# Three half events of gate and up at the end of the Wo block, and another order of units and events in the first group

## The chip, the cores and the metric

The kernel runs on one core of one Trainium2 chip. The metric is the device time of one execution in microseconds; lower is better. The kernel before takes 2827.48 us (median of three runs, 2826.17 to 2828.43).

## What is computed

One transformer block over 2048 rows of 1024 features, float32 in and out:

```python
x = x + _layernorm(_L0_attn_ref(_layernorm(x), Wq, Wk, Wv, Wo))
x = x + _layernorm(_L0_ffn_ref(_layernorm(x), gate_codes, gate_scales, ...))
```

Attention has 16 heads of 64, rotary embedding and a causal mask. The feed-forward part, with 2752 inner features, has weights that are stored as 4-bit codes with a scale for every 64 inputs:

```python
vals = NF4[codes].reshape(out_dim, in_dim // BLOCK, BLOCK)
W = (vals * scales[:, :, None]).reshape(out_dim, in_dim)
gate = x @ Wg.T; up = x @ Wu.T
y = (silu(gate) * up) @ Wd.T
```

## The kernel before

Every float32 operand of a product is split into a high and a low fp16 half, and a product is three matmuls (high x high, high x low, low x high).

The program is a row of blocks, each with one instruction stream for each engine; all engines leave a block together. Two blocks matter here.

**The Wo block** (L1269 to L1435) multiplies the attention output by Wo, adds the input, and normalizes twice, tile by tile of 128 rows, 16 tiles. TensorE (L1311) does for step n: transposes of tile n+1 into `tp4` (L1328), 48 products of tile n into `ap4` (L1319), transposes of tile n-2 of the normalized rows into `tp5` (L1349). ScalarE (L1367) and VectorE (L1401) turn `tp5` into the high and low halves of `xnT`, the operand of everything behind. The steps 14 to 17 end the block: no product is left, and the transposes of tiles 14 and 15 wait for VectorE's chain. SP loads the first gate and up weights, which are ready as fp16 halves in memory, into `wgu_first` early in this block (L1298).

**The group block** (L1531 onward) does the feed-forward part in 11 groups g of 256 inner features.

- An **event** e (0 to 7) is gate and up for one chunk of 512 rows (e // 2) and one half of the group's features (e % 2): 24 products of gate, then 24 of up, into two banks of `gp` (L1609). A **half event** is one of the two. ScalarE applies silu (L1705), VectorE multiplies by up (L1800), ScalarE and VectorE make the high half (L1683) and the low half (L1784) for the down products. `gp` holds two events: event e+2 waits (`s_it`) until L1800 has read event e.
- **down(c)** multiplies chunk c by the down weights: 8 output tiles d of 6 products each into four banks of `yp` (L1630); VectorE **adds** each to `y_rows` (L1762). Tile d+4 waits for the add of tile d (`s_add`). The tiles 0 and 1 of down(0) also wait for the group's down weights (`s_wlo`): tile 0 for units 0 and 2, tile 1 for units 1 and 3.
- A **unit** r (0 to 11) turns 128 x 512 codes into weights: ScalarE makes the codes float (L503) and eight straight lines of them (L496), VectorE joins the lines (L519, L525, L536), multiplies by the scales (L539), ScalarE and VectorE make the high (L1671) and low half (L543). Units 0 to 3 are the group's own down weights, 4 to 7 the next group's gate, 8 to 11 its up. SP loads codes and scales of a unit as a buffer comes free (L485, L488).
- ScalarE and VectorE follow one list (`group_events`, L1484): ("DQ", r) is a unit, ("EV", e) an event, ("ADD", c, r) the eight adds of down(c) woven into the eight steps of unit r. The halves of an item are made inside the item that follows it (`high`, `low`). The list before is DQ 0, EV 0, DQ 1, EV 1, DQ 2, EV 2, DQ 3, EV 3, ADD 0 with unit 4, DQ 5, EV 4, DQ 6, EV 5, ADD 1 with unit 7, DQ 8, EV 6, DQ 9, EV 7, ADD 2 with unit 10, ADD 3 with unit 11. TensorE does events 0 to 3, down(0), events 4 and 5, down(1), events 6 and 7, down(2), down(3).
- GpSimd sets `y_rows` to zero at the start of the block (L1564); VectorE waits for that (`s_z`) ahead of its first instruction of group 0.

## Time and profile before

| | |
|---|---|
| median of three runs | 2827.48 us |
| the profiled execution | 2827.99 us |
| its span in the trace | 2826.2 us |
| TensorE busy | 2672.3 us, 95% |
| VectorE busy | 2079.3 us, 74% |
| ScalarE busy | 1827.3 us, 65% |
| GpSimd busy | 630.4 us, 22% |

Times of single instructions are microseconds from the start of the span. PE is TensorE, DVE is VectorE, ACT is ScalarE, POOL is GpSimd. A matmul's row gives its start and a modelled end; matmuls overlap, so the distance of two starts is what one costs. A value in brackets at the end of a row is the idle time of the engine ahead of that row, and what ended it.

### The profile page before, as it was taken

Reading aid. Unit: us, or ns where it says so; the run is one execution under the profiler, and the core shown is the slowest. Engines: PE = TensorE matmul, PEld = TensorE weight load, DVE = VectorE, ACT = ScalarE, POOL = GpSimd, SP = SyncE. Lnnn points to the kernel's source line nnn. Section 1 sums busy time; section 2 is a strip of 40 time slices with the busy share of each in tenths; the row PEclk is TensorE's granted clock in tenths of the full one; section 3 lists DMA queues with packets and bytes.
Section 4 is the critical chain, followed back from the end, with each engine's and each line's share of the span. In section 5 each row is a group of like instructions: output and inputs, shape, how many; then the busy total and the mean of one; then the engine's idle time right before and its main releaser. Section 6 shows DMA issues by size and latency. Waiting matters only on the chain. (4 is left out here: it accounts for less than half of the span.)

```text
span 2826.2 us, 50183 instructions
## 1 busy us (share of the span) xinstructions
PE 2672.3 (95%) x19664; PEld 1466.8 (52%) x19664; DVE 2079.3 (74%) x3516; ACT 1827.3 (65%) x2498; POOL 630.4 (22%) x415
## 2 busy tenths in 40 slices
PE   3999999989999999989979999999999999999996
PEld 1454444458888888755534444444444444444442
DVE  5975666567788777556657887878878887887784
ACT  3723333369999999942247777676767667677765
POOL 0100000048888888831120000000000000000005
PEclk9999999999999999999989999999999999999998
DMA  4443322221122111213211111111211111111116
GB/s 140 119 169 106 107 68 68 76 71 44 51 54 55 44 42 51 77 59 106 84 58 50 48 53 53 49 50 53 53 52 46 53 53 53 46 52 53 53 60 208
DMA packets 83762, 196.66 MB, mean 70 GB/s; under 512 B 13264, under 2 KB 17744, under 8 KB 83280
## 3 DMA queue, kind: packets, MB, share of 16 engines
q1 hardware_dynamic: 83536, 193.58, 23.2%
q8 instruction: 149, 2.44, 0.4%
q14 instruction: 77, 0.63, 0.1%
HBM read 157.81 MB, written 35.72 MB: 68 GB/s over the span
## 5 line engine op out<-in xcount | busy, mean ns | idle before, releaser
L496 ACT ACTIVATE shared<-shared,offsets 128x512 f32<-128x512 f32 x992 | 660.5, 715 | 84.7 <-DVE shared L525 46.2
L1042 POOL TENSOR_TENSOR shared<-shared 128x1024 f16<-128x1024 f32 (+1 forms) x256 | 523.1, 2071 | 117.7 <-ACT shared L1177 108.8
L1630 PE MATMUL yp<-wo_ahead,shared 128*128 128x512 f16 x2016 | 449.9, 381 | 19.3 <-DVE region L1758 7.0
L1609 PE MATMUL gp<-region,ring 128*128 128x512 f16 x2112 | 460.8, 380 | 4.9 <-DVEq L1748 3.3
L329 DVE TENSOR_REDUCE maxima<-sx 128x1 f32<-128x512 f32 (+3 forms) x640 | 362.9, 604 | 97.0 <-PE sx L319 64.3
L1609 PE MATMUL gp<-region,head 128*128 128x512 f16 x1920 | 416.8, 379 | 0.0
L525 DVE TENSOR_TENSOR shared<-shared 128x512 f32<-128x512 f32 x496 | 341.9, 689 | 28.2 <-ACT shared L496 0.5
L1172 ACT ACTIVATE shared<-st,coef 128x1024 f16<-128x1024 f32 (+1 forms) x320 | 321.2, 1004 | 46.6 <-PE st L1105 40.4
L443 POOL TENSOR_TENSOR maxima<-maxima,eps 128x1 f32<-128x1 f32 x48 | 9.6, 201 | 1503.1 <-ACT shared L1731 1318.5
L874 PE MATMUL pq<-region,ht 128*128 128x512 f16 x1536 | 338.1, 379 | 2.9 <-DVEq L928 2.9
L1609 PEld LDWEIGHTS gp<-region,ring 128*128 128x128 f16 x2112 | 207.0, 98 | 255.8 <-issue 6.1
L1630 PEld LDWEIGHTS yp<-wo_ahead,shared 128*128 128x128 f16 x2016 | 196.6, 98 | 262.9 <-DVE region L1762 12.4
L1177 ACT ACTIVATE shared<-st,coef 128x1024 f32<-128x1024 f32 (+1 forms) x320 | 320.8, 1002 | 17.9 <-POOL shared L1042 17.5
L1609 PEld LDWEIGHTS gp<-region,head 128*128 128x128 f16 x1920 | 187.8, 98 | 226.6
L1138 PE MATMUL ob<-region,shared 128*128 128x65 f16 x2176 | 263.3, 193 | 5.6 <-POOL shared L1042 5.5
L1140 PE MATMUL ob<-region,shared 128*128 128x64 f16 x2176 | 264.6, 196 | 0.0
L1142 PE MATMUL ob<-region,shared 128*128 128x65 f16 x2176 | 261.8, 192 | 0.0
L874 PEld LDWEIGHTS pq<-region,ht 128*128 128x128 f16 x1536 | 149.6, 98 | 181.3 <-issue 3.4
L519 DVE SCALAR_TENSOR_TENSOR shared<-shared 128x512 f32<-128x512 f32 x248 | 170.7, 688 | 82.1 <-ACT shared L496 66.9
L1140 PEld LDWEIGHTS ob<-region,shared 128*128 128x128 f16 x2176 | 204.5, 97 | 39.9 <-issue 0.8
L1762 DVE TENSOR_TENSOR region<-yp,region 128x512 f32<-128x512 f32 x320 | 220.4, 689 | 0.0
L1138 PEld LDWEIGHTS ob<-region,shared 128*128 128x128 f16 x2176 | 206.2, 97 | 20.3 <-POOL shared L1042 6.8
(160 smaller groups left out, 3894.1 us busy)
## 6 DMA issues: line engine op xcount, KB each, us to landing
qk_pairs<-r_pair SPq DMA_DIRECT2D x128, 128.0 KB, 2.3
shared<-in_down_codes SPq DMA_DIRECT2D x42, 256.0 KB, 3.0
shared<-in_down_scales SPq DMA_DIRECT2D x84, 128.0 KB, 3.3
shared<-in_gate_codes SPq DMA_DIRECT2D x40, 256.0 KB, 3.1
shared<-in_gate_scales SPq DMA_DIRECT2D x80, 128.0 KB, 3.3
shared<-in_up_codes SPq DMA_DIRECT2D x40, 256.0 KB, 3.1
shared<-in_up_scales SPq DMA_DIRECT2D x80, 128.0 KB, 3.4
xt<-in_x SPq DMA_DIRECT2D x16, 512.0 KB, 5.4
```

What stands on the lines that cost most here:

```text
L329: v.tensor_reduce(mx[:, qt, c:c + 1], banks[:, (head % 2 * NX + k) % 2, 0:w], AX_X, ALU.max, negate=True).then_inc(s_xr.sem, 1)
L496: a.activation(line[:, k % 4, :], code7, ACT.Identity, scale=slope, bias=offsets[:, k:k + 1]).then_inc(s_L.sem, 1)
L525: v.tensor_tensor(out, out, line[:, k % 4, :], op).then_inc(s_use.sem, 1)
L874: mm = pe.matmul(pq[:, c, :], wt_pair[:, u, a, k, :], hT[:, b, k, c * CH:(c + 1) * CH], start=(k == 0 and a == b), stop=(k == KT - 1 and a ...
L1042: eng.tensor_tensor(pt_pair[:, n0(u, g) % PT_RING, 1, 0:w], probs[:, n0(u, g) % P_RING, 0:w], pt_pair[:, n0(u, g) % PT_RING, 0, 0:w], ALU. ...
L1138: pe.matmul(ob[:, m % 2, c_out:c_out + DV], p_hi, v_hi_at, start=(first and b == 0), stop=False, skip_group_check=True)
L1140: pe.matmul(ob[:, m % 2, c_out:c_out + D], p_hi, v_lo_at, start=False, stop=False, skip_group_check=True)
L1142: mm = pe.matmul(ob[:, m % 2, c_out:c_out + DV], p_lo, v_hi_at, start=False, stop=(kt == 2 * m + tile), skip_group_check=True)
L1172: a.activation(pt_pair[:, n0(u, g) % PT_RING, 0, 0:w], st3[:, n0(u, g) % 2, 0:w], ACT.Exp, scale=col(coef, 0)).then_inc(s_phi.sem, 1)
L1177: a.activation(probs[:, n0(u, g) % P_RING, 0:w], st3[:, n0(u, g) % 2, 0:w], ACT.Exp, scale=col(coef, 0)).then_inc(s_P.sem, 1)
L1609: mm = pe.matmul(gp[:, e % 2, m, :], wgu[par][:, m, a, col0:col0 + P], xnT[:, b, k, tok], start=(k == 0 and a == b), stop=(k == KT - 1 and ...
L1630: mm = pe.matmul(yp[:, d % 4, :], inter[:, c % 2, a, t, j * P:(j + 1) * P], wd[:, b, t * E + n * CH:t * E + (n + 1) * CH], start=(t == 0 a ...
```

## The change

In the Wo block TensorE does three half events behind the transposes: gate of event 0, up of event 0, and gate of event 1. `gp` is allocated ahead of the block, and `tp4` and one half of `ap4` are views of it. SP loads the codes and scales of units 0 and 1 at the end of the Wo block. In group 0 TensorE does the up half of event 1, then events 2, 3, 4, down(0), event 5, down(1), events 6 and 7, down(2), down(3). The list of group 0 on ScalarE and VectorE is another one, and the halves of event 4 (`held`) are made at the end of ADD 0. The groups 1 to 10 keep their order.

```diff
+        gp = ps("gp", [P, 2, 2, CH], F32, ctx)
...
+        EARLY_UNITS = 2
+
+        def half_event(pe, par, m, e, tok, signal):
+
+            for k in range(KT):
+                col0 = k * GW + e % 2 * P
+                for a, b in ((0, 0), (0, 1), (1, 0)):
+                    mm = pe.matmul(gp[:, e % 2, m, :], wgu[par][:, m, a, col0:col0 + P], xnT[:, b, k, tok],
+                                   start=(k == 0 and a == b), stop=(k == KT - 1 and a == 1))
+            mm.then_inc(signal.sem, 1)
...
-        tp4 = ps("tp4", [P, KT, P], F32, c4)
-        ap4 = ps("ap4", [P, 2, 2, CH], F32, c4)
+        tp4 = gp[:, 0, :, :].rearrange("p m c -> p (m c)").rearrange("p (k q) -> p k q", q=P)
+        ap_odd = ps("ap_odd", [P, 2, CH], F32, c4)
+        ap4 = [gp[:, 1, :, :], ap_odd[:, :, :]]
...
+                sp.wait_ge(s_mm.sem, s_mm.done(ST - 1))
+                for r in range(EARLY_UNITS):
+                    load_unit(sp, work, LEAD + r, r % 2, 2, 0, r)
...
+                first_rows = slice(0, CH)
                 for n in range(-2, ST + 2):
                     step(Step(n))
+                    if n == ST - 1:
+                        pe.wait_ge(d_gu.sems[0], d_gu.done(0))
+                        half_event(pe, 0, 0, 0, first_rows, s_g)
+                    if n == ST:
+                        half_event(pe, 0, 1, 0, first_rows, s_u)
+                    if n == ST + 1:
+                        pe.wait_ge(s_x1.sem, s_x1.room(ST))
+                        half_event(pe, 0, 0, 1, first_rows, s_g)
...
+            if g == 0:
+                ev = [("EV", 0), ("EV", 1), ("DQ", 0), ("EV", 2), ("DQ", 1), ("EV", 3), ("DQ", 2), ("EV", 4), ("DQ", 3),
+                      ("ADD", 0, 4), ("DQ", 5), ("EV", 5), ("ADD", 1, 6), ("DQ", 7), ("EV", 6), ("DQ", 8),
+                      ("EV", 7), ("ADD", 2, 9), ("ADD", 3, 10), ("DQ", 11)]
...
-                    gate_up(0, both)
+                    gate_up(0, both if g else [1])
                     gate_up(1, both)
-                    if last:
+                    if g == 0:
+                        gate_up(2, [0])
+                        down(0, all_rows)
+                        gate_up(2, [1])
+                        down(1, all_rows)
+                        gate_up(3, both)
+                        down(2, all_rows)
+                    elif last:
...
+                    held = ("EV", 4) if g == 0 else None
+                    for kind, at, *unit in group_events(g, last):
...
-                            high(before)
+                            high(None if before == held else before)
                             lines_above(a, work, g * PER + (LEAD + r))
+                            if kind == "ADD" and at == 0:
+                                high(held)
```

TensorE's stream at the seam of the two blocks, before, from the transposes of tile 13 (L1349 are transposes, L1609 the first product of event 0):

```order
L1349 MATMUL tp<-ident,wo_ahead 128x128 [waits s_xlo,s_xn]
L1349 MATMUL tp<-ident,wo_ahead 128x128 x7
L1349 MATMUL tp<-ident,wo_ahead 128x128 [waits s_xlo,s_xn]
L1349 MATMUL tp<-ident,wo_ahead 128x128 x7
L1349 MATMUL tp<-ident,wo_ahead 128x128 [waits s_xlo,s_xn]
L1349 MATMUL tp<-ident,wo_ahead 128x128 x7
L1270 UNCONDITIONAL_BRANCH
L1582 UNCONDITIONAL_BRANCH [waits barrier_Pool_Activation_PE_DVE_SP_release]
L1609 MATMUL gp<-region,ring 128x512 [waits s_wlo,s_it,d_gu0]
```

The same place of the change, from behind the transposes of tile 13 (L1369 are transposes, L1236 the products of a half event):

```order
L1236 MATMUL gp<-region,ring 128x512 [waits d_gu0]
L1236 MATMUL gp<-region,ring 128x512 x23
L1369 MATMUL tp<-ident,wo_ahead 128x128 [waits s_xlo,s_xn]
L1369 MATMUL tp<-ident,wo_ahead 128x128 x7
L1236 MATMUL gp<-region,ring 128x512 x24
L1369 MATMUL tp<-ident,wo_ahead 128x128 [waits s_xlo,s_xn]
L1369 MATMUL tp<-ident,wo_ahead 128x128 x7
L1236 MATMUL gp<-region,ring 128x512 [waits s_x1]
L1236 MATMUL gp<-region,ring 128x512 x23
L1287 UNCONDITIONAL_BRANCH
L1610 UNCONDITIONAL_BRANCH [waits barrier_Pool_Activation_PE_DVE_SP_release]
L1236 MATMUL gp<-region,ring 128x512 [waits s_it]
```

A half event now stands behind the transposes of each of the last three tiles, the third of them as the last work ahead of the block's exit.

VectorE's stream behind the seam, before (L519 to L539 are unit 0, L1800 is event 0):

```order
L1745 UNCONDITIONAL_BRANCH [waits barrier_Pool_Activation_PE_DVE_SP_release]
L519 SCALAR_TENSOR_TENSOR shared<-shared 128x512 [waits s_L,s_z]
L525 TENSOR_TENSOR shared<-shared 128x512 [waits s_use,s_L] x2
L519 SCALAR_TENSOR_TENSOR shared<-shared 128x512 [waits s_L]
L525 TENSOR_TENSOR shared<-shared 128x512 [waits s_use,s_L] x2
L536 TENSOR_TENSOR shared<-shared 128x512 [waits s_use]
L539 TENSOR_TENSOR shared<-shared 128x512 [waits s_nf]
L1800 SCALAR_TENSOR_TENSOR sg<-gp,coef,sg 128x512 [waits s_u,s_sg]
```

And of the change (L1840 are events 0 and 1, L1823 their low halves):

```order
L1784 UNCONDITIONAL_BRANCH [waits barrier_Pool_Activation_PE_DVE_SP_release]
L1840 SCALAR_TENSOR_TENSOR sg<-gp,coef,sg 128x512 [waits s_u,s_sg,s_z]
L1840 SCALAR_TENSOR_TENSOR sg<-gp,coef,sg 128x512 [waits s_u,s_sg]
L1823 TENSOR_TENSOR shared<-sg,shared 128x512 [waits s_ihi]
L519 SCALAR_TENSOR_TENSOR shared<-shared 128x512 [waits s_L]
L1823 TENSOR_TENSOR shared<-sg,shared 128x512 [waits s_ihi]
L525 TENSOR_TENSOR shared<-shared 128x512 [waits s_use,s_L] x2
```

The wait for the zeroed rows (`s_z`) stays ahead of the first instruction, which is now event 0 and no longer unit 0.

VectorE's stream at the end of group 0, before, from the last steps of ADD 3 (L1762 are adds, L536 and L539 the last steps of unit 11, L543 its low half, and the rest group 1's unit 0):

```order
L1762 TENSOR_TENSOR region<-yp,region 128x512 [waits s_add,s_y]
L536 TENSOR_TENSOR shared<-shared 128x512 [waits s_use]
L1762 TENSOR_TENSOR region<-yp,region 128x512 [waits s_add,s_y]
L539 TENSOR_TENSOR shared<-shared 128x512 [waits s_nf]
L1762 TENSOR_TENSOR region<-yp,region 128x512 [waits s_add,s_y]
L543 SCALAR_TENSOR_TENSOR head<-shared,wfac,head 128x512 [waits s_whi]
L519 SCALAR_TENSOR_TENSOR shared<-shared 128x512 [waits s_L]
```

And of the change, from the last add of down(3) (L1801; the first L543 is unit 10's low half, the last is unit 11's):

```order
L1801 TENSOR_TENSOR region<-yp,region 128x512 [waits s_add,s_y]
L519 SCALAR_TENSOR_TENSOR shared<-shared 128x512 [waits s_L]
L543 SCALAR_TENSOR_TENSOR head<-shared,wfac,head 128x512 [waits s_whi]
L525 TENSOR_TENSOR shared<-shared 128x512 [waits s_use,s_L] x2
L519 SCALAR_TENSOR_TENSOR shared<-shared 128x512 [waits s_L]
L525 TENSOR_TENSOR shared<-shared 128x512 [waits s_use,s_L] x2
L536 TENSOR_TENSOR shared<-shared 128x512 [waits s_use]
L539 TENSOR_TENSOR shared<-shared 128x512 [waits s_nf]
L543 SCALAR_TENSOR_TENSOR head<-shared,wfac,head 128x512 [waits s_whi]
```

Unit 11 as a whole stands behind the last add now; it was woven into the adds of down(3).

## Rows read from the trace of the kernel before

**Rows 1.** Busy time by stretch: length, then each engine, granted clock, DMA share, GB/s.
```profile
1400.00:1450.00 50.00, 34.79 (x164) 17.37 (x162) 24.16 (x42) 11.32 (x13) 14.74 (x13) 0.83 0.22 74
...
1700.00:2700.00 1000.00, 994.14 (x4599) 449.01 (x4598) 805.66 (x1249) 706.28 (x1091) 0.00 (x0) 1.00 0.18 51
```
**Rows 2.** TensorE's timeline at the seam: start, length, operation, idle time ahead.
```profile
1420.81 1.04 PE L1349 MATMUL tp<-ident,wo_ahead 128*128 128x128 f32 x8
1424.31 1.07 PE L1349 MATMUL tp<-ident,wo_ahead 128*128 128x128 f32 x8 [2.46 <-DVE region L1401]
1434.86 1.94 PE L1349 MATMUL tp<-ident,wo_ahead 128*128 128x128 f32 x8 [9.49 <-DVE region L1401]
1440.06 43.43 PE L1609 MATMUL gp<-region,ring 128*128 128x512 f16 x192 [3.26 <-DVEq L1748]
...
1491.79 10.15 PE L1630 MATMUL yp<-wo_ahead,shared 128*128 128x512 f16 x39 [6.36 <-DVE wo_ahead L543]
1501.78 20.88 PE L1609 MATMUL gp<-region,ring 128*128 128x512 f16 x96
```
**Rows 3.** VectorE's timeline at the seam.
```profile
1433.49 1.22 DVE L1401 TENSOR_TENSOR region<-tp,region 128x1024 f16<-128x1024 f32 x1
1437.89 1.23 DVE L1401 TENSOR_TENSOR region<-tp,region 128x1024 f16<-128x1024 f32 x1 [3.18 <-ACT region L1367]
1453.50 0.69 DVE L519 SCALAR_TENSOR_TENSOR shared<-shared 128x512 f32<-128x512 f32 x1 [14.38 <-POOL region L1564]
...
1458.74 0.69 DVE L539 TENSOR_TENSOR shared<-shared 128x512 f32<-128x512 f32 x1
```
**Rows 4.** GpSimd's timeline at the seam.
```profile
1439.71 13.75 POOL L1564 MEMSET region<- 128x16384 f32 x1 [7.16 <-POOLq L1270]
```
**Rows 5.** TensorE's timeline at the start of group 1.
```profile
1574.30 41.60 PE L1609 MATMUL gp<-region,head 128*128 128x512 f16 x192
1615.74 5.34 PE L1630 MATMUL yp<-wo_ahead,shared 128*128 128x512 f16 x24
1621.23 5.35 PE L1630 MATMUL yp<-wo_ahead,shared 128*128 128x512 f16 x24
```
**Rows 6.** ScalarE's timeline in group 0 and at the start of group 1.
```profile
1460.10 0.71 ACT L503 ACTIVATE shared<-shared,offsets 128x512 f32<-128x512 int32 x1
...
1463.31 0.61 ACT L1683 ACTIVATE shared<-sg 128x512 f16<-128x512 f32 x1
...
1490.86 0.71 ACT L503 ACTIVATE shared<-shared,offsets 128x512 f32<-128x512 int32 x1
...
1576.30 0.71 ACT L503 ACTIVATE shared<-shared,offsets 128x512 f32<-128x512 int32 x1
```
**Rows 7.** VectorE's timeline in group 0, from unit 1 to the last add.
```profile
1469.00 0.69 DVE L539 TENSOR_TENSOR shared<-shared 128x512 f32<-128x512 f32 x1
...
1495.32 0.68 DVE L1762 TENSOR_TENSOR region<-yp,region 128x512 f32<-128x512 f32 x1
...
1504.31 0.69 DVE L519 SCALAR_TENSOR_TENSOR shared<-shared 128x512 f32<-128x512 f32 x1
...
1510.02 0.69 DVE L539 TENSOR_TENSOR shared<-shared 128x512 f32<-128x512 f32 x1
1512.42 0.75 DVE L1800 SCALAR_TENSOR_TENSOR sg<-gp,coef,sg 128x512 f32<-128x512 f32 x1 [1.71 <-PE gp L1609]
...
1520.28 0.69 DVE L539 TENSOR_TENSOR shared<-shared 128x512 f32<-128x512 f32 x1
...
1553.86 0.75 DVE L1800 SCALAR_TENSOR_TENSOR sg<-gp,coef,sg 128x512 f32<-128x512 f32 x1 [2.11 <-PE gp L1609]
...
1575.54 0.69 DVE L1762 TENSOR_TENSOR region<-yp,region 128x512 f32<-128x512 f32 x1
```
**Rows 8.** Busy time by stretch around the hole in down(0), columns as in rows 1.
```profile
1488.00:1492.00 4.00, 0.21 (x1) 0.13 (x2) 3.49 (x5) 1.74 (x3) 0.00 (x0) 0.52 0.17 30
...
1494.00:1496.00 2.00, 2.00 (x9) 0.79 (x8) 1.29 (x3) 1.91 (x4) 0.00 (x0) 0.75 0.00 0
```

More of the change, by code:

```diff
@@ L1216, in build @@
         c3.close()
+        gp = ps("gp", [P, 2, 2, CH], F32, ctx)
+        s_g = signal("s_g")
+        s_u = signal("s_u", 1)
+        s_x1 = signal("s_x1", 2)
+        wgu = [ring, head0[:, :, :].rearrange("p (m a) c -> p m a c", m=2)]
+        work = dequant_buffers(shared[:, 0:6, :].bitcast(F32).rearrange("p r (h n) -> p (r h) n", n=CH))
+        EARLY_UNITS = 2
[6 more added lines that the diff above has]
+            mm.then_inc(signal.sem, 1)
         c4 = ctx.enter_context(ExitStack())
@@ L1243, in build @@
         s_ap = signal("s_ap")
-        s_x1 = signal("s_x1", 2)
         s_raw4 = signal("s_raw4")
@@ L1313, in _ @@
             def _(pe):
-                for s in (s_t4, s_mm, s_t5):
+                for s in (s_t4, s_mm, s_t5, s_u):
                     pe.sem_inc(s.sem, s.credit)
@@ L1372, in step @@
                         a.wait_ge(s_mm.sem, s_mm.room(i))
-                        a.activation(oT[:, u, 0, :, :], tp4[:, :, :], ACT.Copy).then_inc(s_ohi.sem, 1)
+                        a.activation(oT[:, u, 0, :, :], tp4, ACT.Copy).then_inc(s_ohi.sem, 1)
                     if st.has(-1, ST):
@@ L1376, in step @@
                         a.wait_ge(s_rs.sem, s_rs.done(i))
-                        a.activation(ap4[:, u, :, :], ap4[:, u, :, :], ACT.Identity,
+                        a.activation(ap4[u], ap4[u], ACT.Identity,
                                      bias=st4[:, u, 15:16], scale=st4[:, u, 14:15]).then_inc(s_ap.sem, 1)
@@ L1405, in step @@
                         v.wait_ge(s_ohi.sem, s_ohi.done(i))
-                        v.tensor_tensor(oT[:, u, 1, :, :], tp4[:, :, :], oT[:, u, 0, :, :],
+                        v.tensor_tensor(oT[:, u, 1, :, :], tp4, oT[:, u, 0, :, :],
                                         ALU.subtract).then_inc(s_ol4.sem, 1)
@@ L1412, in step @@
                         v.wait_ge(s_mm.sem, s_mm.done(i))
-                        layernorm_stats(v, chain, (ap4[:, u, 0, :], ap4[:, u, 1, :]), s1, s_raw4)
+                        layernorm_stats(v, chain, (ap4[u][:, 0, :], ap4[u][:, 1, :]), s1, s_raw4)
                         v.wait_ge(s_raw4.sem, s_raw4.done(i))
@@ L1419, in step @@
                         v.wait_ge(s_ap.sem, s_ap.done(i))
-                        v.tensor_tensor(xres[:, u, :], ap4[:, u, :, :].rearrange("p n c -> p (n c)"), xres[:, u, :],
+                        v.tensor_tensor(xres[:, u, :], ap4[u].rearrange("p n c -> p (n c)"), xres[:, u, :],
                                         ALU.add).then_inc(s_x1.sem, 1)
@@ L1443, in build @@
         c5 = ctx.enter_context(ExitStack())
-        wgu = [ring, head0[:, :, :].rearrange("p (m a) c -> p m a c", m=2)]
         st6 = maxima[:, 0:32].rearrange("p (u c) -> p u c", u=2)
-        work = dequant_buffers(shared[:, 0:6, :].bitcast(F32).rearrange("p r (h n) -> p (r h) n", n=CH))
         inter = shared[:, 6:8, :].rearrange("p u (a t c) -> p u a t c", a=2, t=2)
@@ L1482, in build, with group_events @@
         ADDS = 8 * SC
-        def group_events(last):
+        def group_events(g, last):
             ev = []
@@ L1535, in body @@
                 def body(g, par, last, short_next):
-                    for r in range(UNITS if last else PER):
+                    for r in range(0 if g else EARLY_UNITS, UNITS if last else PER):
                         m, _, _, q = unit_place(r, par)
@@ L1583, in _ @@
             def _(pe):
-                pe.sem_inc(s_u.sem, s_u.credit)
                 pe.sem_inc(s_y.sem, s_y.credit)
-                pe.wait_ge(d_gu.sems[0], d_gu.done(0))
                 def body(g, par, last, short_next):
@@ L1601, in gate_up @@
                                 mm.then_inc(s_u.sem, 1)
+                                continue
+                            if g == 0 and e == 1:
+                                half_event(pe, par, 1, e, tok, s_u)
                                 continue
@@ L1692, in body @@
                     before = None
-                    for kind, at, *unit in group_events(last):
+                    held = ("EV", 4) if g == 0 else None
+                    for kind, at, *unit in group_events(g, last):
                         r = (None if last else unit[0]) if kind == "ADD" else at
@@ L1788, in body @@
                     before = None
-                    for kind, at, *unit in group_events(last):
+                    held = ("EV", 4) if g == 0 else None
+                    for kind, at, *unit in group_events(g, last):
                         r = (None if last else unit[0]) if kind == "ADD" else at
@@ L1808, in body @@
                                 if step == 0:
-                                    low(before)
+                                    low(None if before == held else before)
                                 if kind == "ADD":
                                     add(at, step)
+                            if kind == "ADD" and at == 0:
+                                low(held)
                             before = ("DQ", r)
```

5 lines of the change are left out of this document (1 added, 4 removed).

## The prediction, made before the changed kernel had run

> **What bounds the kernel now.** I read the busy time by stretch first. In the steady groups TensorE is busy 994 of 1000 us; in the stretch around the seam between the Wo block and the group block it is busy 34.79 of 50 us at a mean clock of 0.83 [rows 1]. TensorE's timeline then shows the holes of the seam: 2.46 us before the transposes of tile 14, 9.49 us before those of tile 15, 3.26 us before the first gate product, 15.2 us in all, and later 6.36 us inside down(0), before 39 products [rows 2]. The first two end with VectorE's L1401, the last with the low half of unit 3. VectorE's timeline shows a longer wait behind the seam: 14.38 us for GpSimd's memset, so that no work of group 0 begins there before 1453.50 [rows 3, 4].
>
> What carries the time on is seen one group later. In group 1 TensorE runs 192 products without a hole, then 24 of down(0), and the 25th starts at 1621.23 [rows 5], just after the first add of down(0) has freed a buffer. That add stands 44 us behind the start of the group's unit chain on ScalarE (L503 at 1576.30 [rows 6]). Behind it the events wait for TensorE, and the pattern repeats. So the end of the program moves by as much as that 25th product moves, and this is what I work out, on the clock of the profiled execution. A product costs 0.2158 us (192 from 1574.30 to 1615.74 [rows 5]), a half event 24 x 0.2158 = 5.18, an event 10.36.
>
> **The half events in the Wo block.** The first follows tile 13's transposes (1420.81 [rows 2]) and runs 1421.7 to 1426.9. Tile 14's transposes move from 1424.31 to 1426.9; VectorE takes their result only at 1433.49 [rows 3], which covers it. The second ends at 1433.0. Tile 15's transposes still wait for L1401 (1433.49 + 1.22) and start at 1434.86; with a hole of under 2 us ahead they should run at the full clock, in 0.9 and not 1.94. The third half event runs from 1435.8 to 1441.1. It is cost, not cover: the block used to end with VectorE at 1437.89 + 1.23 = 1439.12, and all engines leave it together. The bounds are 0, if the exit does not wait for TensorE's products, and 2.0. I take **2.0**, since every queue's first instruction behind the seam stands close behind the last operation ahead of it (memset 0.59, TensorE 0.94 [rows 2, 3, 4]).
>
> The holes of 15.2 us look like room for 15.5 us of products [rows 2]. The Trainium skill (Perfetto Trace Analysis, Optimization Strategy) says to find the gaps on the engine one optimizes and make what ends them come sooner. By that alone the sum would be 15.5 - 2.0 = 13.5 us of gain; by the rows of VectorE it is what follows.
>
> **The memset.** It begins at 1441.1 + 0.6 and takes 13.75 [rows 4], so VectorE begins at **1455.5** (before: 1453.50). The loads of units 0 and 1 that SP now issues in the Wo block gain nothing: ScalarE's wait for them lay beside the memset. They cost nothing either, as SP has only its last store ahead.
>
> **TensorE behind the seam.** The up half of event 1 runs 1442.0 to 1447.2. Event 2 needs the buffer of event 0, whose L1800 (0.74) starts at 1455.5: TensorE is idle for 9 us and starts event 2 at 1456.3. Such holes drop the clock: the 192 products behind the seam took 43.43 us, those of group 1 41.60 [rows 2, 5], so 1.8 is added; bounds 0 and 1.8. Event 2 ends at 1468.5.
>
> **Unit 0.** ScalarE cannot start its lines until event 0's high half (L1683, 0.61 [rows 6]), so L503 stands at 1456.9, and the product with the scales ends 9.59 later (1460.10 to 1469.00 + 0.69 [rows 6, 7]), 1466.4. That is ahead of event 2: from here the events set the pace. L1800 follows an event's end by 0.28 (1501.78 + 10.36, 1512.42 [rows 2, 7]), a unit ends 8.55 behind it (1520.28 + 0.69 [rows 7]), again ahead of the next event. Event 3 ends at 1478.8, event 4 at 1489.2.
>
> **Down products later.** down(0) now needs units 2 and 3, and unit 3 stands behind event 4. Its first line product is at 1489.5 + 1.3; without a conversion in it a unit takes 5.93 (1453.50 to 1458.74 + 0.69 [rows 3]), so it ends at 1496.7. ScalarE, free of unit 3's lines at about 1494.2, first makes five lines of unit 4 in 3.2 (1460.10 to 1463.31 [rows 6]), to 1497.4, then the two halves take 0.7 and 0.8: 1498.95. TensorE stands for 6.7 us; the remaining 39 products then take 9.99 as before (1491.79 to 1501.78 [rows 2]). Event 5 starts at 1508.9 with 288 products done. Before, 288 were done at 1512.14: TensorE leads by **3.2**.
>
> **The held conversion.** Event 4's half overwrites what down(0) reads, so it waits for its last product, 1509.1. On ScalarE's queue unit 5 stands behind it: L503 at 1509.7, end at 1519.4, while event 5 ends at 1519.3. A tie. Unit 6's L503 is then at 1520.1, its first add 4.46 later (1490.86 to 1495.32 [rows 6, 7]), and TensorE's fifth output tile, ready at 1524.5, waits until 1525.3. The lead is 2.4, and event 7's L1800 stands at 1551.5 (before: 1553.86 [rows 7]).
>
> **The end of group 0.** Before, two units with adds follow event 7, and group 1's L503 comes 22.44 later (1553.86 to 1576.30 [rows 6, 7]). Now three follow, and the third stands behind the last add. That add moves to 1575.54 - 2.4 = 1573.1; unit 11 begins 0.6 later, takes 6.4 (1504.31 to 1510.02 + 0.69 [rows 7]), and ScalarE needs 0.7 for its half: L503 of group 1 at 1580.8, **4.5 later** than before, although TensorE ends group 0 at 1571.9 and not 1574.3.
>
> **Group 1.** The first add and unit 3 come 4.5 later too. TensorE runs ahead, waits 0.8 for unit 11 and 5.3 in down(0) for unit 3, until 1621.4. Behind a hole of 6.36 the clock stood at 0.52 and then 0.75 [rows 8]; the 15 products up to the 25th then take 4.3 to 4.9 and not 3.2. The 25th starts at 1625.8 to 1626.3 against 1621.23: 4.6 to 5.1 late. I take **+4.7**.
>
> **The sum.** 2.0 (exit) + 1.8 (clock behind the memset) and the order of units, less the products done early, give +4.7 on the profiled 2827.99, 2832.7. That execution is 0.5 above the median, 2827.48, so I forecast **2832.2 us**. No change means within 0.2%, about what a measurement can tell, 5.65 us to each side. Without the exit term it is 2830.2; with each of the three restarts 0.5 dearer and ScalarE 1 us later, 2834.7.
>
> **Rivals.**
> - *The holes are simply filled.* If VectorE's late start held nothing up, the three half events, 15.5, would count in full less the 2.0 of the exit: 2827.5 - 13.5 = 2814.0. For it speaks TensorE's share; against it the 14.38 us wait, which the change leaves on VectorE's queue, and the two-buffer limit at event 2.
> - *The lead survives.* If unit 11 is done by the time the last add is, the 2.4 us lead of event 7 goes through: 2825.1. Against it stands the order: unit 11's first line is behind the last add.
> - *The clock does not fall.* Without 1.8 behind the memset, 1.6 behind unit 3 and 0.2 in group 1 the sum is +1.1: 2828.6. Against it: [rows 8], half clock within a hole of 6.4 us.
> - *ScalarE loses the tie (slower).* If unit 5 ends later than event 5 by 1 us or more on VectorE (past 1520.4), every microsecond goes on: unit 6, the wait in down(1), event 7, group 1. The held conversion sits at the head of ScalarE's in-order queue and allows 0.2 us. At 2 us late it is +6.7: 2834.2, at 3 us 2835.2. For it: six small estimates lie ahead of that point; against it: each is taken from a row.
>
> **How the numbers follow.** The forecast as worked out, +2.5 to +5.6, has a chance of 0.48; the slower rival 0.33; the clock rival 0.08, the surviving lead 0.06, the filled holes 0.05. Faster 0.05; same 0.48 + 0.08 + 0.06 = 0.62; slower 0.33. The range 2825 to 2837 leaves out the filled holes and the far ends of the slower case.
>
> **What would show it.** Right: TensorE's third half event ends at about 1441 and the memset starts 0.6 behind it; a hole of 9 us in front of event 2; one of 6 to 7 us inside down(0); VectorE's unit 11 after the last add; group 1's first L503 near 1580.8; TensorE waiting some 5 us in group 1's down(0); the same distance from group to group as before from group 2 on. Wrong: a memset that starts at 1439.7, VectorE working before 1453, or group 1's L503 at or before 1576.

## The result, and the profile after

The changed kernel takes 2834.43 us (median of nine runs, 2830.42 to 2835.60) against 2826.44 us of the kernel before on the same chip (nine runs, 2824.60 to 2830.50). The ratio is 1.0025, with an interval of 1.0016 to 1.0033: slower by 4.5 to 9.3 us. The forecast was 2832.2. The profiled execution took 2834.95 us with a span of 2833.1.

Busy time hardly moved, as the change adds no work (the first lines of the page, to be held against the table of before):

```profile
span 2833.1 us, 50181 instructions
PE 2674.1 (94%) x19664; PEld 1465.5 (52%) x19664; DVE 2079.6 (73%) x3516; ACT 1824.5 (64%) x2498; POOL 630.0 (22%) x415
```

TensorE's timeline at the seam, after (L1369 transposes, L1236 half events, L1638 events, L1659 down products), answers to [rows 2]:

```profile
1421.11 1.04 PE L1369 MATMUL tp<-ident,wo_ahead 128*128 128x128 f32 x8
1421.98 5.34 PE L1236 MATMUL gp<-region,ring 128*128 128x512 f16 x24
...
1428.03 5.34 PE L1236 MATMUL gp<-region,ring 128*128 128x512 f16 x24
1435.15 1.06 PE L1369 MATMUL tp<-ident,wo_ahead 128*128 128x128 f32 x8 [1.77 <-DVE region L1430]
1436.05 5.34 PE L1236 MATMUL gp<-region,ring 128*128 128x512 f16 x24
1441.87 5.34 PE L1236 MATMUL gp<-region,ring 128*128 128x512 f16 x24 [0.47 <-DVEq L1787]
1456.58 34.09 PE L1638 MATMUL gp<-region,ring 128*128 128x512 f16 x144 [9.37 <-DVE sg L1840]
1490.51 0.81 PE L1659 MATMUL yp<-wo_ahead,shared 128*128 128x512 f16 x3
...
1500.26 10.09 PE L1659 MATMUL yp<-wo_ahead,shared 128*128 128x512 f16 x39 [6.53 <-DVE wo_ahead L543]
1510.18 10.52 PE L1638 MATMUL gp<-region,ring 128*128 128x512 f16 x48
```

The half events fill the holes of 9.49 and 2.46 us of before almost completely, and the third ends at 1441.39. But the hole comes back one step later, 9.37 us in front of event 2 behind VectorE's L1840, and a second one, 6.53 us, stands inside down(0), behind unit 3's low half. What was filled was idle time of TensorE that cost nothing as long as VectorE stood behind the memset (e2 shows it). GpSimd's, VectorE's and ScalarE's timelines show what did cost (L1592 is the memset; L1840 at 1455.77 event 0's product, at 1552.77 event 7's; L1801 the first add of down(2) and the last of group 0; L539 the end of unit 11; L1719 at 1510.44 the held conversion, at 1555.34 the high half of event 7; L503 the start of a unit; to be held against [rows 3, 4, 6, 7]):

```profile
1441.99 13.75 POOL L1592 MEMSET region<- 128x16384 f32 x1 [9.15 <-POOLq L1287]
```

```profile
1455.77 1.41 DVE L1840 SCALAR_TENSOR_TENSOR sg<-gp,coef,sg 128x512 f32<-128x512 f32 x2 [17.24 <-POOL region L1592]
...
1552.77 0.75 DVE L1840 SCALAR_TENSOR_TENSOR sg<-gp,coef,sg 128x512 f32<-128x512 f32 x1 [1.29 <-PE gp L1638]
...
1556.60 0.68 DVE L1801 TENSOR_TENSOR region<-yp,region 128x512 f32<-128x512 f32 x1
...
1575.26 0.68 DVE L1801 TENSOR_TENSOR region<-yp,region 128x512 f32<-128x512 f32 x1
...
1581.56 0.69 DVE L539 TENSOR_TENSOR shared<-shared 128x512 f32<-128x512 f32 x1
```

```profile
1510.44 0.63 ACT L1719 ACTIVATE shared<-sg 128x512 f16<-128x512 f32 x1 [6.64 <-PE yp L1659]
...
1552.14 0.70 ACT L503 ACTIVATE shared<-shared,offsets 128x512 f32<-128x512 int32 x1
...
1555.34 0.62 ACT L1719 ACTIVATE shared<-sg 128x512 f16<-128x512 f32 x1
...
1582.91 0.71 ACT L503 ACTIVATE shared<-shared,offsets 128x512 f32<-128x512 int32 x1
```

The memset starts 0.6 behind the end of the third half event, 2.28 later than before, and VectorE stands until it ends. At the other end of the group unit 11 follows the last add, and group 1's L503 stands at 1582.91 against 1576.30: 6.6 later, although event 7's product (1552.77 against 1553.86) is 1.1 earlier. In group 1 TensorE arrives early and waits, which answers to [rows 5]:

```profile
1583.85 32.55 PE L1638 MATMUL gp<-region,head 128*128 128x512 f16 x150 [1.41 <-DVE head L543]
...
1623.55 9.89 PE L1659 MATMUL yp<-wo_ahead,shared 128*128 128x512 f16 x39 [5.21 <-DVE wo_ahead L543]
...
1705.79 41.60 PE L1638 MATMUL gp<-region,ring 128*128 128x512 f16 x192
```

Group 2's first product starts at 1705.79, before at 1698.94. From there to the end of the span it is 1127.31 us, before 1127.26. So of the 6.85 us by which group 2 starts later, 0.30 is there ahead of tile 13's transposes, and all the rest arises between them and group 2.

### The profile page after: what moved, and what is told of

Same layout as the page of the kernel before. It is cut to its first block and busy times, and to the rows that moved or that the text cites. A ratio compares the mean times of both kernels' runs of the same rounds, so it can differ in the third digit from the quotient of the medians.

```text
span 2833.1 us, 50181 instructions
## 1 busy us (share of the span) xinstructions
PE 2674.1 (94%) x19664; PEld 1465.5 (52%) x19664; DVE 2079.6 (73%) x3516; ACT 1824.5 (64%) x2498; POOL 630.0 (22%) x415
## 5 line engine op out<-in xcount | busy, mean ns | idle before, releaser
L1659 PE MATMUL yp<-wo_ahead,shared 128*128 128x512 f16 x2016 | 450.3, 381 | 24.8 <-DVE wo_ahead L543 12.7
L1638 PE MATMUL gp<-region,ring 128*128 128x512 f16 x2016 | 441.1, 381 | 10.9 <-DVE sg L1840 10.9
L1638 PE MATMUL gp<-region,head 128*128 128x512 f16 x1920 | 417.0, 379 | 1.4 <-DVE head L543 1.4
L1659 PEld LDWEIGHTS yp<-wo_ahead,shared 128*128 128x128 f16 x2016 | 196.5, 98 | 269.0 <-DVE wo_ahead L543 14.6
L1638 PEld LDWEIGHTS gp<-region,ring 128*128 128x128 f16 x2016 | 197.8, 98 | 251.4 <-DVE sg L1840 11.9
L1638 PEld LDWEIGHTS gp<-region,head 128*128 128x128 f16 x1920 | 187.8, 98 | 228.2 <-DVE head L543 1.9
L1801 DVE TENSOR_TENSOR region<-yp,region 128x512 f32<-128x512 f32 x320 | 218.5, 683 | 1.2 <-PE yp L1659 1.2
L519 DVE SCALAR_TENSOR_TENSOR shared<-shared 128x512 f32<-128x512 f32 x248 | 170.1, 686 | 66.5 <-ACT shared L496 66.0
```

The lines of the kernel that those rows point to most:

```text
L1638: mm = pe.matmul(gp[:, e % 2, m, :], wgu[par][:, m, a, col0:col0 + P], xnT[:, b, k, tok], start=(k == 0 and a == b), stop=(k == KT - 1 and ...
L1659: mm = pe.matmul(yp[:, d % 4, :], inter[:, c % 2, a, t, j * P:(j + 1) * P], wd[:, b, t * E + n * CH:t * E + (n + 1) * CH], start=(t == 0 a ...
L1801: v.tensor_tensor(y_at, yp[:, d % 4, :], y_at, ALU.add).then_inc(s_add.sem, 1)
```

## The experiments

Each was measured beside the kernel before, e5 to e8 on another chip than the other runs of the table from e1 on. One profile of each kernel is at hand, and the stretches ahead of the seam and behind group 1 differ from execution to execution: up to the transposes of tile 13 by 4 us (1416.88 to 1421.11), behind the start of group 2 by 3 us (1125.0 to 1127.9). So beside the medians I give the length of the **stretch** from the start of tile 13's transposes to the first product of group 2, read from TensorE's timelines; before it is 1698.94 - 1420.81 = 278.13. The two measures agree in the order of the large differences and not in their size: against before, the medians lie between 2.8 us below the stretch (e3, e4) and 1.4 above it (the changed kernel). A difference of 3 us or less between two kernels is not settled where the two disagree.

| kernel | median us | ratio to before (interval) | stretch us | against before |
|---|---|---|---|---|
| the changed kernel | 2834.43 | 1.0025 (1.0016 to 1.0033) | 284.68 | +6.6 |
| e1: no third half event | 2828.37 | 1.0001 (0.9992 to 1.0010) | 280.91 | +2.8 |
| e2: order of before | 2830.03 | 1.0007 (0.9998 to 1.0016) | 280.54 | +2.4 |
| e3: TensorE kept busy | 2830.45 | 1.0012 (1.0003 to 1.0021) | 284.09 | +6.0 |
| e4: rows zeroed early | 2820.22 | 0.9974 (0.9963 to 0.9986) | 273.86 | -4.3 |
| e5: before, rows zeroed early | 2820.27 | 0.9979 (0.9970 to 0.9988) | 271.89 | -6.2 |
| e6: e4 with the order of before | 2815.25 | 0.9965 (0.9952 to 0.9979) | 268.82 | -9.3 |
| e7: last unit woven | 2832.83 | 1.0023 (1.0014 to 1.0033) | 284.98 | +6.9 |
| e8: e4 without third half event | 2825.52 | 0.9997 (0.9988 to 1.0006) | 277.62 | -0.5 |
| e9: e6 without third half event | 2814.09 | 0.9953 (0.9939 to 0.9967) | 265.96 | -12.2 |
| e10: e6 without half events | 2816.83 | 0.9962 (0.9949 to 0.9976) | 270.37 | -7.8 |

The medians of before that belong to them were 2827.3 for e1 to e8, 2826.9 for e9 and e10.

**e1, no third half event.** TensorE does gate of event 1 behind the seam, as before.

```diff
-                    if n == ST + 1:
-                        pe.wait_ge(s_x1.sem, s_x1.room(ST))
-                        half_event(pe, 0, 0, 1, first_rows, s_g)
...
-                            if g == 0 and e == 1:
-                                half_event(pe, par, 1, e, tok, s_u)
-                                continue
```

> The changed kernel without the third half event: gate of event 1 goes back behind the seam, all else stays. Theory (the third half event holds all engines at the block's exit, and the memset, VectorE and event 2 move with it): the block ends with VectorE's L1430, 2.9 us sooner; memset starts near 1439.1 instead of 1441.99, event 2 near 1453.7 instead of 1456.58; the time falls by 2.9 us, or by up to 5 if the shorter hole (about 4 us instead of 9.4) spares part of the clock's fall. Rival A (the exit costs nothing because the memset or VectorE would be late anyway): no change, the 2.0 us are a story. Rival B (products done early are a gain that is lost again here): 5.2 us slower.

Measured: 2828.37, the stretch 3.8 us shorter than that of the changed kernel. The block ends with VectorE again and the memset starts 18.02 behind the transposes of tile 13 (1436.35 - 1418.33), with the third half event 20.88. That is 2.86. The rest, 0.9, fits the clock: event 1 now stands inside the wait for the memset and leaves a hole of 2.81 instead of 9.37, and the 144 products behind it take 31.09 to the next start (1450.94 to 1482.03), with the third half event 33.93 (1456.58 to 1490.51). By the medians the gain is 6.1 us, more than the 5 that the theory allowed; what the other 2.3 are, no trace shows.

```profile
1436.23 11.90 PE L1632 MATMUL gp<-region,ring 128*128 128x512 f16 x48 [2.79 <-DVEq L1781]
1450.94 31.25 PE L1632 MATMUL gp<-region,ring 128*128 128x512 f16 x144 [2.81 <-DVE sg L1834]
1482.03 0.81 PE L1653 MATMUL yp<-wo_ahead,shared 128*128 128x512 f16 x3
```

The clock did fall in this run, but earlier: without the third half event TensorE has only tile 15's transposes between a hole of 1.77 us and one of 2.79, the granted clock is 0.50 in the window from 1437 to 1439, and the 48 products of event 1 take 11.90 instead of 10.52. That lay inside the wait for the memset.

So the third half event is a loss here: it works in time that was free, and moves the end of the block, which was not.

**e2, the order of before.** The half events and the early loads stay; the list of group 0 on ScalarE and VectorE and TensorE's order are those of before.

```diff
-            if g == 0:
-                ev = [("EV", 0), ("EV", 1), ("DQ", 0), ("EV", 2), ("DQ", 1), ("EV", 3), ("DQ", 2), ("EV", 4), ("DQ", 3),
-                      ("ADD", 0, 4), ("DQ", 5), ("EV", 5), ("ADD", 1, 6), ("DQ", 7), ("EV", 6), ("DQ", 8),
-                      ("EV", 7), ("ADD", 2, 9), ("ADD", 3, 10), ("DQ", 11)]
...
-                    if g == 0:
-                        gate_up(2, [0])
-                        down(0, all_rows)
-                        gate_up(2, [1])
-                        down(1, all_rows)
-                        gate_up(3, both)
-                        down(2, all_rows)
-                    elif last:
+                    if last:
```

> The three half events and the early loads stay, but group 0 has its old list and TensorE its old order (events 2, 3, down(0), events 4, 5, ...). Theory (the order is what costs most: unit 11 behind the last add, minus a lead of 2.4 us): only the later start of VectorE is left, 1455.8 against 1453.5, so 2.3 us slower than before, 4.7 us faster than the change. In the trace event 2 waits for event 0 until about 1462.5 and group 1's first L503 stands near 1578.6. Rival (the half events at the seam, their hole and the clock are the loss, the order is neutral): as slow as the change, about 7 us above before.

Measured: 2830.03, as the theory has it: the stretch is 4.1 us shorter than with the new order and 2.4 longer than before (4.7 and 2.3 expected), although TensorE now waits longer in front of event 2:

```profile
1461.90 23.66 PE L1634 MATMUL gp<-region,ring 128*128 128x512 f16 x96 [15.22 <-DVE sg L1827]
1485.39 2.11 PE L1655 MATMUL yp<-wo_ahead,shared 128*128 128x512 f16 x9
1493.52 10.91 PE L1655 MATMUL yp<-wo_ahead,shared 128*128 128x512 f16 x39 [6.02 <-DVE wo_ahead L543]
...
1576.79 41.60 PE L1634 MATMUL gp<-region,head 128*128 128x512 f16 x192
```

A hole of 15.22 us, and the program is faster. TensorE starts group 1 at 1576.79, the changed kernel at 1573.21, and that is no loss, because there it only waits in group 1. What is carried on is ScalarE's L503 of group 1, 1578.29 here and 1582.91 there. The three half events, 15.5 us of products, gain nothing here over before: the block ends 2.0 us later, and the units with it.

**e3, TensorE kept busy.** 42 products whose result nobody reads stand in front of event 2, so that no hole is left there.

```diff
                     gate_up(0, both if g else [1])
+                    for _ in range(42 if g == 0 else 0):
+                        pe.matmul(yp[:, 0, :], wgu[0][:, 0, 0, 0:P], xnT[:, 0, 0, 0:CH], start=True, stop=True)
```

> The changed kernel with 42 products more on TensorE, into a bank of yp that down(0) overwrites later, between the up half of event 1 and event 2: the 9.4 us hole is filled, nothing else moves. Theory (events 2 to 4 take 33.9 us instead of 31.1 because the clock falls in the hole, and group 0 goes at the pace of its events): 2.8 us faster than the change, the three events back to 31.1 us. Rival (VectorE's chain sets the pace of group 0 and the slow products are hidden): no change within 1 us.

In the changed kernel the granted clock falls inside the hole and comes back only behind 1461 (windows; the columns are the length, PE's busy time, the granted clock, the DMA share and GB/s):

```profile
1449.00:1451.00 2.00, 0.00 (x0) 1.00 0.00 0
1451.00:1453.00 2.00, 0.00 (x0) 0.78 0.00 0
1453.00:1455.00 2.00, 0.00 (x0) 0.50 0.00 0
...
1459.00:1461.00 2.00, 2.00 (x6) 0.50 0.00 0
1461.00:1463.00 2.00, 2.00 (x8) 0.66 0.00 0
1463.00:1465.00 2.00, 2.00 (x11) 1.00 0.00 0
```

With the 42 products it is 1.00 in every window from 1447 to 1471. TensorE's timeline then:

```profile
1444.86 9.23 PE L1667 MATMUL yp<-region,ring 128*128 128x512 f16 x42
1454.40 31.25 PE L1638 MATMUL gp<-region,ring 128*128 128x512 f16 x144 [0.31 <-DVE sg L1842]
1485.49 0.81 PE L1659 MATMUL yp<-wo_ahead,shared 128*128 128x512 f16 x3
...
1496.26 10.92 PE L1659 MATMUL yp<-wo_ahead,shared 128*128 128x512 f16 x39 [7.55 <-DVE wo_ahead L543]
1507.02 10.52 PE L1638 MATMUL gp<-region,ring 128*128 128x512 f16 x48
```

Measured: 2830.45, and a stretch only 0.6 us shorter than that of the changed kernel. The 2.84 us that the clock had cost over 144 products (33.93 against 31.09) do come back. But most goes again at the next wait: from event 2's start to the restart of down(0) it is 41.86 instead of 43.68, so the hole there grows from 6.53 to 7.55, and the 39 products behind it take 10.76 to the next start instead of 9.92. The units of weights are as late as the events: unit 0 starts at 1454.91, 0.5 behind event 2, and they follow every 10.25 us, hardly less than an event's 10.36. Down(0) ends 0.96 earlier, counted from the transposes, and by the trace that is what the fall of the clock cost. The trace thus lies near the rival (under 1 us), while the medians, 3.7 us by the ratios 1.0025 and 1.0012, lie above the theory's 2.8, with intervals that overlap. That the fall costs about 1 us at the end is the trace's reading alone.

**e4, the rows of y zeroed early.** GpSimd sets each tile of `y_rows` to zero in the Wo block, behind that tile's second root. Its loop over the tiles is written out for this (not shown).

```diff
+                    pool.memset(y_rows[:, i, :], 0.0).then_inc(s_z.sem, 1)
...
-                pool.memset(y_rows[:, :, :], 0.0).then_inc(s_z.sem, 1)
...
-                v.wait_ge(s_z.sem, s_z.done(0))
+                v.wait_ge(s_z.sem, s_z.done(ST - 1))
```

> The changed kernel with the zeroing of y_rows done in the Wo block, tile by tile, behind GpSimd's two small operations of each tile; VectorE's wait is then over at the seam. Theory (the memset behind the seam is the gate of the events in front of the units): VectorE starts event 0 near 1442, event 2 starts near 1447.2 right behind the up half of event 1, no hole and no fall of the clock; 9.4 + 2.8 = 12.2 us faster than the change, about 4.5 to 5 us faster than before. Rival (the order makes VectorE's chain the bound of group 0 in any case): at most the 2 to 3 us of the clock.

Measured: 2820.22, the stretch 10.8 us shorter than that of the changed kernel (14.2 by the medians; 12.2 expected), and the first result under before.

```profile
1444.52 31.24 PE L1638 MATMUL gp<-region,ring 128*128 128x512 f16 x144
...
1485.35 10.86 PE L1659 MATMUL yp<-wo_ahead,shared 128*128 128x512 f16 x39 [6.53 <-DVE wo_ahead L543]
```

The hole in front of event 2 is gone. The one inside down(0) is 6.53 as in the changed kernel, since the new order puts unit 3 behind event 4 with or without the memset. The memset of 13.75 us was the gate of the seam. The early zero is not quite free: tile 15's transposes stand 14.45 us behind tile 13's, in the changed kernel 14.04.

**e5, the kernel before, with its rows zeroed early.** The same edit as in e4, without the change.

> The kernel before with one thing changed: the rows of y are set to zero tile by tile on GpSimd during the Wo block and not in one memset behind it. Theory (the memset is the gate of the seam, in this kernel too): VectorE no longer stands 14.38 us behind the seam; its first unit starts once the loads of units 0 and 1 have landed, near 1445 us, some 6 us earlier than before; the hole of 6.36 us inside down(0) shrinks to under 1 us; group 1's L503 comes 6 to 8 us earlier, and the time is 2819 to 2821 us, about 7 us under before. Rival (the memset lay beside work that would have bound the seam anyway, so only the changed kernel gains by its going): within 2 us of before, 2825 to 2829 us, the hole inside down(0) still at 5 us or more.

Measured: 2820.27, the stretch 6.2 shorter than before. L503 of unit 0 still waits 6.74 us for the scales, but VectorE no longer waits for GpSimd; the hole of 6.36 us behind unit 3 is gone, and 0.85 us is left in down(0), for an add. So the memset was the gate of the kernel before too and cost it 6.2 us by the stretch, 7.0 by the medians. With it gone, the change as a whole gains nothing: the medians of e4 and e5 are equal, and the stretch of e4 is 2.0 longer.

```profile
1441.08 0.72 ACT L503 ACTIVATE shared<-shared,offsets 128x512 f32<-128x512 int32 x1 [6.74 <-DMA shared<-in_down_scales]
```

```profile
1485.98 5.35 PE L1630 MATMUL yp<-wo_ahead,shared 128*128 128x512 f16 x24 [0.85 <-DVE region L1762]
```

**e6, half events and early loads with the order of before and the early zero.** The edits of e2 and e4 together.

> The changed kernel with the order of group 0 as before (units first, down products early) and the rows of y set to zero tile by tile in the Wo block: of the change only the three half events and the early loads are left. Theory (order costs 4 us where units are the bound): TensorE must still wait some 5 us in front of event 2, since event 0's product by VectorE stands behind unit 0, but no extra unit is left behind event 7; group 1's L503 comes 7 to 9 us before that of before, 2818 to 2820 us, the same as the early zero with the new order (2820.2) or up to 2 us better. Rival (with the memset gone the new order is what pays, as the events no longer wait): slower than the early zero with the new order by 2 us or more, 2822 to 2826 us.

Measured: 2815.25, below what either theory gave. The new order costs 5.0 us of the stretch here (e4 against e6). It was wanted so that the events need not wait for units; here they do wait, 3.65 us in front of event 2 and 7.10 in down(0), and the program is faster, since unit 0 starts as soon as the block ends, 21.13 us behind the transposes of tile 13; in e4 it stands behind event 0's high half and starts 24.59 behind them (1442.77 - 1418.18). The second unit follows after 8.97 us here and after 10.28 in e4, and from there the units follow one another in either case, here every 10.25 us.

```profile
1439.79 0.72 ACT L503 ACTIVATE shared<-shared,offsets 128x512 f32<-128x512 int32 x1 [4.55 <-PEq L1288]
...
1448.76 0.71 ACT L503 ACTIVATE shared<-shared,offsets 128x512 f32<-128x512 int32 x1
...
1459.01 0.71 ACT L503 ACTIVATE shared<-shared,offsets 128x512 f32<-128x512 int32 x1
```

**e7, the last unit woven.** In the changed kernel the extra unit comes ahead of the adds of token tile 2.

```diff
-                      ("EV", 7), ("ADD", 2, 9), ("ADD", 3, 10), ("DQ", 11)]
+                      ("EV", 7), ("DQ", 9), ("ADD", 2, 10), ("ADD", 3, 11)]
```

> The changed kernel with the last four entries of group 0 in another order: the extra unit of weights comes ahead of the adds of token tile 2 instead of behind the adds of token tile 3, so that the last unit is woven with adds again. Theory (what counts is that three units follow event 7, whatever their places, since VectorE works without a pause from there): group 1's L503 within 1 us of 1582.9, the time within 1.5 us of the changed kernel, 2833 to 2836 us, although TensorE's down products end 4 us or so later. Rival (the unit behind the last add is itself the cost, because nothing covers it): group 1's L503 near 1576, 2827 to 2829 us.

Measured: 2832.83, the same as the changed kernel within the intervals; the theory's lower end, 2833, was missed by 0.2. L503 of group 1 stands at 1582.35, 161.88 behind the transposes (changed kernel 161.80). The hole only changes its place: 6.46 us in down(2), and none in group 1.

```profile
1563.68 17.62 PE L1659 MATMUL yp<-wo_ahead,shared 128*128 128x512 f16 x72 [6.46 <-DVE region L1801]
1581.13 41.60 PE L1638 MATMUL gp<-region,head 128*128 128x512 f16 x192
1622.58 10.52 PE L1659 MATMUL yp<-wo_ahead,shared 128*128 128x512 f16 x48
```

So it is not the unwoven unit that costs, as one could read from my step on the end of group 0. What is left, and fits, is that three units instead of two follow event 7; no run changes that number alone.

**e8, early zero without the third half event.** The edits of e1 and e4 together.

> The changed kernel with the rows of y set to zero in the Wo block and without the third half event. Behind the memset the third half event cost about 4 us with its clock fall. Theory (without the memset TensorE is the bound of the first 10 us behind the seam, and there 5.2 us of products done early are worth more than the 2.3 us that the block ends later): leaving it out costs 2 to 4 us against the early zero with it (2820.2), so 2822 to 2824 us. Rival (a half event that holds the end of the block is a loss in any case): leaving it out gains 2 us or more, 2816 to 2818 us.

Measured: 2825.52, 5.3 above e4 and 1.5 above the theory's range; the stretch is 3.8 longer, as expected. The sign of the third half event turns with the gate: 3.8 us lost behind the memset (e1), 3.8 gained without it. In the new order unit 0 stands behind event 1 on VectorE, and event 1 is now a whole event behind the seam: the L503 of unit 1 stands 38.53 us behind the transposes of tile 13, in e4 34.87.

**e9, the first two half events, order of before, early zero.** The edits of e1, e2 and e4 together.

> The version with the early zero and the order of group 0 as before (2815.3), now with the first two half events alone. Theory (with units first the units of weights are the bound of the seam, they start when the block ends, and the third half event ends the block 2.3 us later): the block ends 2.3 us earlier, group 1's L503 and the end of the program come 2 to 3 us earlier, 2812 to 2814 us; the hole inside down(0) is still there, at 4 us or more. Rival (the third half event is worth its 5.2 us of products here as it was with the new order, where leaving it out cost 5.3 us): 2818 to 2821 us, the hole inside down(0) under 2 us.

Measured: 2814.09, the lowest median of all and at the theory's upper end, 0.9953 (0.9939 to 0.9967) of before. The stretch is 2.9 shorter than in e6; the medians, 1.2 apart, do not tell the two apart by themselves. The first L503 stands 18.27 behind the transposes, with the third half event 21.13: the end of the block again. The rival, that the third half event pays here too, falls: the time is below its range, and the hole in down(0) is 6.13 where it expected under 2. So with the order of before the third half event costs 2.9 us of the stretch even without the memset.

```profile
1436.16 0.72 ACT L503 ACTIVATE shared<-shared,offsets 128x512 f32<-128x512 int32 x1 [1.68 <-PEq L1288]
```

```profile
1436.20 32.53 PE L1628 MATMUL gp<-region,ring 128*128 128x512 f16 x144 [2.79 <-DVEq L1768]
...
1476.81 10.06 PE L1649 MATMUL yp<-wo_ahead,shared 128*128 128x512 f16 x39 [6.13 <-DVE wo_ahead L543]
```

**e10, no half event.** What is left of the change is the early load of units 0 and 1, and that the Wo block uses banks of `gp`.

> The same with no half event at all: the kernel before with the early zero and the early loads of units 0 and 1. Theory (the early loads start the unit chain at the end of the block, but without the half events TensorE cannot follow, so that TensorE's own products become the bound): 2818 to 2820.5 us, within 2 us of the early zero alone (2820.3), no hole of over 1 us inside down(0). Rival (the early loads alone bring what the version with the half events gained, 5 us): 2812 to 2816 us.

Measured: 2816.83, between the two expectations: 1.2 below the theory's range and 0.8 above the rival's. TensorE runs from 1439.75 through down(0) without a hole, so it is the bound, as the theory said; yet the early loads gave 1.5 of the stretch (against e5), 3.4 by the medians. The two half events give 4.4 of the stretch and 2.7 by the medians (e9 against e10), where the intervals overlap.

```profile
1439.75 44.02 PE L1624 MATMUL gp<-region,ring 128*128 128x512 f16 x192 [2.93 <-DVEq L1764]
1483.60 10.52 PE L1645 MATMUL yp<-wo_ahead,shared 128*128 128x512 f16 x48
```

## Why the prediction was right in its steps, and where it fell short

The direction, the places and the order of the waits came as worked out; the size was 2.2 us short (2832.2 against 2834.43), inside the range. The likeliest class, within 0.2%, was just missed: the ratio is 1.0025, and its interval covers both sides of 1.0020.

- **Half events in the Wo block.** Held: the first started at 1421.98 (1421.7), the third ended at 1441.39 (1441.1), with the start of the whole stretch 0.30 later. The exit waits for TensorE; the term of 2.0 is 1.98 on that clock (memset 20.88 behind the transposes, before 18.90). The step gave tile 15's transposes the full clock, which held (1.06 against 1.94), but did not carry that to the end of the block: in e1, without the third, it ends 0.9 earlier than before. Against that the third half event costs 2.86.
- **The memset.** Held: VectorE at 1455.77 against 1455.5. e4 and e5 show that it was the gate in both kernels.
- **TensorE behind the seam.** The hole is 9.37 (forecast 9), event 2 starts at 1456.58 (1456.3). **The clock is the first mis-sized term**: 1.8 was taken from a hole of 3.26 behind one of 9.49 [rows 2], and the bound was 0 to 1.8; it was 2.85 (33.93 for 144 products of 0.2158): the clock stood at 0.50 when the products came, and was back at 1.00 only from 1463. As a cost to the end the trace of e3 gives less, about 1 us. The rival in which the clock does not fall was priced at 1.8 + 1.6 + 0.2 as if each came through in full; by that trace the first comes through by a third, and no run tests the other two.
- **Unit 0.** Held: L503 at 1457.09 against 1456.9.
- **Down products later.** The hole is 6.53, with 0.94 ahead of it. By the step's own times (1489.2 to 1498.95, less nine products) TensorE stands 7.8 in all and not 6.7, and the trace gives 7.8 too (1490.51 to 1500.26). Event 5 starts at 1510.18 instead of 1508.9, from the clock (1.05) and the later start (0.3). The lead is 2.0 and not 3.2.
- **Held conversion.** Held, tie and all: unit 5 ends at 1520.72, event 5's product starts at 1520.82, and TensorE waits 0.69 (0.8). So the slower rival, ScalarE losing the tie, did not happen. Its time, 2834 to 2835, is what was measured, but by other terms; that agreement proves nothing for it.
- **End of group 0. The second mis-sized term**: from event 7's product to L503 it takes 30.14, not 29.3. Event 7 leads by 1.09 on VectorE, yet on ScalarE the unit around it starts at 1552.14 against 1552.42, only 0.28 earlier, and the half that opens the adds (L1719, 3.2 behind L503) is ScalarE's. The first add is 3.83 behind L1840, before it was 3.03. The step let the last add move by event 7's lead of 2.4; its own start of unit 6, 1520.1 against 1521.64 for the unit at that place before, gave the units a lead of 1.5 only, and the 0.84 is about that difference. A lead on one of two engines that work in step is not a lead. The unit in question, before:

```profile
1552.42 0.71 ACT L503 ACTIVATE shared<-shared,offsets 128x512 f32<-128x512 int32 x1
```

- **Group 1.** Held: waits of 1.41 (0.8 forecast) and 5.21 (5.3).
- **The sum.** +4.7 was forecast on the profiled execution, +6.85 is measured at group 2: 0.30 lies ahead of the stretch, 1.05 is the clock, 0.84 the end of group 0; that makes 6.9. By the trace of e3 only the last 1 us or so of the 2.85 counts, since at the full clock the units would have been the bound; the 1.8 in the forecast's sum is then hidden behind them.

The Trainium skill (Perfetto Trace Analysis, Optimization Strategy) says to find the gaps of the engine that one optimizes and to make what ends them come sooner. The runs agree with that: the memset held the end of the hole in front of event 2 in the changed kernel and, through the units, of the one inside down(0) before, and where it was moved the time fell by 14.2 us (e4) and 7.0 us (e5). The 13.5 us that the prediction derived from that rule are another thing, the gaps filled and not ended sooner.

The change, which fills them and takes the new order, lost 4.5 to 9.3 us, and with the order of before the filling gained nothing (e2). With the memset gone the first two half events gave 2.7 to 4.4 us (e9 against e10).

What stays open: why the medians and the stretch differ by 2 to 3 us, for the early loads (3.4 and 1.5), for the clock in e3 (3.7 and 0.6) and for the third half event in e1 (6.1 and 3.8); one profile of each kernel does not settle that. No run has the early loads alone with the memset in its old place, so that they gain nothing there is read from the waits only.

## What to carry to other kernels

Before work is moved into the idle time of the busiest engine, ask which engine is late when that idle time ends: here VectorE stood 14 us for one memset before and 17 us after, and no product done early could pass it. Remove the gate first and then try each part of the change again, since a part's sign can turn: in the new order the third half event costs 3.8 us of the stretch behind the memset and gains 3.8 without it, and in the order of before it costs 2.9 without it. The order that leaves the larger hole can be the faster one (e2, e6). Where all engines leave a block together, work put at its end on an engine that is not last is free only up to the end of the one that is.

## What was not expected of the hardware

- The length of a hole alone did not tell whether the granted clock fell. In e1 a hole of 2.81 us in front of event 2, behind 48 products, left it at 1.00; one of 2.79 us in the same run, behind only eight transposes and a hole of 1.77, had it at 0.50, and the 48 products behind it took 1.4 us longer.
- In a hole of 9.37 us (the changed kernel) the clock had fallen to 0.50 by the window from 1453 and was back at 1.00 from 1463, which cost 2.85 us over 144 products. Behind a hole of 15.22 us (e2) the first 96 products took 23.5 us to the next start, 2.8 more than at the full clock; the longer hole cost no more.
- Sixteen memsets of 128 x 1024 floats took 0.95 us each on GpSimd, 15.2 us together, in time in which it otherwise waited for VectorE; the single one of 128 x 16384 took 13.75 us, all of it waited for by VectorE.
